# Two attention layers on one core: a head step reordered, projection sums moved, the last head cut finer, tail and prologue reordered

## The chip, the cores and the metric

One core of a Trainium2 chip runs the whole program. The metric is the device time of one execution in microseconds (us), the median of the runs shown. Engines are named as the profile names them: PE is TensorE (matmul), DVE is VectorE, ACT is ScalarE, POOL is GpSimd, SP is SyncE, which here only starts DMAs. PSUM is the memory that matmuls write; SBUF holds everything else on the core.

## The reference, cut to what matters

Eight images of 512 channels and 32x32 = 1024 positions go through two layers.

```python
# layer 0: group norm, 8 heads of 64 channels, projection, residual
xn = group_norm(x, norm_w, norm_b)
q, k, v = split(einsum('bchw,oc->bohw', xn, qkv_w).reshape(B * 8, 3 * 64, N), 3, axis=1)
attn = softmax(einsum('bct,bcs->bts', q * scale, k * scale), axis=-1)
h = einsum('bts,bcs->bct', attn, v).reshape(B, C, H, W)
x = einsum('bchw,oc->bohw', h, proj_w) + proj_b[None, :, None, None] + x
# layer 1: one wide head; q and k share weights
q = k = Wq @ x + bq
attention = softmax(q.T @ k, axis=-1)
x = gamma * ((Wv @ x + bv) @ attention.T) + x
```

## The kernel before, in words

**Split numbers.** Every operand of a matmul is held as a high part and a low part, and a product is three matmuls (high by high, high by low, low by high). A matmul takes 128 rows and 512 columns. So ACT makes a high part (an `ACTIVATE` that copies), and DVE makes the low part (a `TENSOR_TENSOR` that subtracts the high part).

**Order.** One image runs after the other. PE runs a loop over images (seven turns, the last image stands behind it): `image`, then `prologue` of the next image. The order on each engine is the order of the code, written out by hand; semaphores tie the engines. Each PSUM area has a pair of semaphores, `filled` (PE has written it) and `drained` (its reader is done), and each use of an area waits until the use before it is drained (`wait_free`).

**PSUM areas.** `s0` and `s1` (two banks of 1024 columns) take the scores of even and odd tiles, `acc` takes the output of a head, and `misc` is cut in two halves of 512, `m0` and `m1`. `m0` takes the query and key products, the row of maxima (`row`, a transpose) and the projection sums; `m1` takes the products for the row maxima, two in turn for each step.

**A head** has eight steps j = 0 to 7, one for each tile of 128 keys. On PE a step of the old kernel is: the first half of a max product for a later head (`max_part(..., only=0)`, into `m1`), the scores of the *next* tile (4 matmuls into `s0` or `s1`), a unit of work (`unit(first)`: 3 matmuls of a query/key product or of a projection sum), attention of this tile by the high part of the exponentials (`head_pv_hi`, 4 matmuls), with the second half of the max product among them, attention of the tile before by the low part (`head_pv_lo`, 2 matmuls), and a second unit. Max products run 11 steps ahead (`MAX_AHEAD`), so they end in step 4 of head 6. At j = 5 the row of maxima of the next head is transposed into `m0`.

On ACT a step is the exponential of the next tile rounded high into `eh` (`e_hi`), then the exponential in full, in place in PSUM (`e_full`). At j = 5, from head 1 on, a copy of the head before (`head_hi`) stands in front of the exponential of tile 6. On DVE a step is the maximum over the first max half (`TENSOR_REDUCE`, drains `m1`), the low part of the exponentials (`el`, drains `s0` or `s1`), and the maximum over the second half. The order at j = 5 puts both maxima ahead of `el`.

**Heads 0 to 6** are divided by their denominators on POOL; DMAs spread the denominators and bring the inverses back. **The last head** (7) takes its queries by halves and is divided on DVE, in `normalise_piece`: a reciprocal and a multiply on 64 rows of `acc`. ACT and POOL then split each piece (`tail_hi`, `tail_lo`).

**Projection sums.** `project_first` sums the first four heads' share for eight blocks (m, n) in `m0`, and `add_proj` on DVE adds each to `x_mid`. `project_last` does the other four heads (p = 2 and p = 3) behind the last head, into `m0`, `m1`, `s0`, `s1`; `add_out` on DVE drains these, then `mid_lo_part` makes low parts of the sum, and layer 1 starts with `project_g(0)`, which goes to `m0`.

**End of an image and prologue.** Layer 1 ends with the denominators of its second half in `s1`. DVE takes their reciprocal, then scales the outputs. The prologue of the next image makes the values (`v`, 12 matmuls each, into `s0` and `s1` in turn), the first query/key products, and eleven max products; `v` 1 needs `s1`.

Of the kernel before, what the change touches and what calls it, by code (L numbers as in the profile page):

```python
# [37 lines left out]
    ("max", 0, 6), ("max", 0, 7), ("v", 6), ("row", 0), ("max", 1, 0), ("v", 7), ("max", 1, 1), ("max", 1, 2),  # L38
# [77 lines left out]
def psum_uses():  # L116
# [10 lines left out]
    for what in PROLOGUE:  # L127
        add(what)
# [29 lines left out]
DVE_LINKS = 9  # L158
# [28 lines left out]
def attention_kernel(nc, x, wqk, wv, wv1, wp, wq1, pb, norm_w, norm_b, bv1, bq1, gamma, group, ident, out):  # L187
    with ExitStack() as ctx:
# [30 lines left out]
        w_p_0 = sb("w_p", [P, 2, C], F32R)  # L219
        w_qk = [sb(f"w_qk{i}", [P, 2, KT, P], F32R) for i in range(2)]  # L220
# [35 lines left out]
        tail_scaled, tail_hi, tail_lo = sem("tail_scaled"), sem("tail_hi"), sem("tail_lo")  # L256
# [63 lines left out]
        w_p = [w_p_0[:], chunk(3), w_p_0[:], x_r[:, 0, :]]  # L320
# [16 lines left out]
        def _(sp):  # L337
# [99 lines left out]
            def image(b, image_x, image_out, next_x):  # L437
                for h in range(HEADS):
# [19 lines left out]
                    if h == 6:  # L458
                        wait_filled(b, ("proj", KT - 1, 1))
                        load_wp(2)  # L460
                        load_wp(3)
                    if h == LAST:
                        load_wv(v1_hl)
                if next_x is not None:
                    wait_filled(b, ("out", KT - 1, 1))
                    sp.dma_start(x_in[:], next_x).then_inc(x_loaded, 16)
                    load_wp(0)
                    wait_filled(b, ("g", 1))
                    load_wqk(0)
# [11 lines left out]
            load_wp(0)  # L481
            sp.wait_ge(wv_out, 16)
# [13 lines left out]
        def _(pool):  # L496
# [22 lines left out]
            def image(b, last):  # L519
# [10 lines left out]
                for i, c in enumerate(PIECES):  # L530
# [22 lines left out]
        def _(act):  # L553
# [55 lines left out]
            def prologue(im, steps):  # L609
                for what in steps:  # L610
                    if what[0] == "v":
                        split_v(im, what[1], 0)
# [20 lines left out]
            def image(b, last):  # L633
# [18 lines left out]
                for h in range(HEADS):  # L652
                    for j in range(ST):
# [16 lines left out]
                        if h == LAST and j in (5, 6):  # L670
                            tail_hi_piece(j - 5)
# [6 lines left out]
                tail_hi_piece(2)  # L678
                mid_hi_part(0, 0)
                tail_hi_piece(3)  # L680
# [27 lines left out]
                for i in range(NH * ST):  # L708
# [22 lines left out]
        def _(dve):  # L731
# [103 lines left out]
            def prologue(im, steps):  # L835
                for what in steps:
                    if what[0] == "v":
# [23 lines left out]
            def image(b, last):  # L861
# [41 lines left out]
                for h in range(HEADS):  # L903
                    for j in range(ST):
                        maximum = max_of(h, j)
                        if h == 6 and 2 <= j <= 5:
                            add_proj(2 + (j - 2) // 2, (j - 2) % 2)
# [13 lines left out]
                        if h in (4, 5) and j >= 6:  # L921
                            add_proj(h - 4, j - 6)
                        if h == LAST and j in (4, 5):
# [106 lines left out]
        def _(pe):  # L1030
# [111 lines left out]
            def prologue(im, steps):  # L1142
                pe.wait_ge(norm_lo, (im + 1) * KT)
                for what in steps:
                    if what[0] == "v":
                        if steps is FIRST_PROLOGUE and what[1] == 0:
                            pe.wait_ge(w_split, KT + 1)
                        project_v(im, what[1], 0)
                    if what[0] == "qk":
# [9 lines left out]
            def image(b, last_image):  # L1159
# [29 lines left out]
                def project_first(m, n, p):  # L1189
# [4 lines left out]
                    if m == 0 and n == 0:  # L1194
                        pe.wait_ge(wp_loaded, 16 * (b * KT + p + 1))
# [5 lines left out]
                def project_last(m, n, p):  # L1201

                    what = ("out", m, n)
                    if p == 2:
                        wait_free(b, what)
                    if m == 0 and n == 0:
                        pe.wait_ge(wp_loaded, 16 * (b * KT + p + 1))
                        pe.wait_ge(h_lo, 1 + b * LAST + min(2 * p + 2, LAST))
                    if m == 0 and p == 3:
                        pe.wait_ge(tail_lo, b * len(PIECES) + 2 * (n + 1))  # L1210
# [10 lines left out]
                for h in range(HEADS):  # L1221
                    for j in range(ST):
                        i = h * ST + j
                        maximum = max_of(h, j)
                        first, second = units(h, j)
                        if maximum:
# [12 lines left out]
                        if j:  # L1239
# [156 lines left out]
```

## Time and profile before

| | before |
|---|---|
| median of 3 runs (lowest to highest) | 3099.09 us (3098.91 to 3102.44) |
| the profiled execution's own time | 3099.15 us |
| its span, first to last instruction | 3097.3 us |
| PE busy, matmuls | 2945.3 us (95%), 12456 |
| DVE busy | 2129.3 us (69%) |
| ACT busy | 1736.0 us (56%) |
| POOL busy | 419.7 us (14%) |
| DMA, mean over the span | 61 GB/s |
| mean granted PE clock | 0.991 |

PE busy divided by its matmuls is 0.236 us; back to back they start 0.23 us apart, though each is shown 0.39 to 0.41 us long, since they overlap. The profiled time is 1.85 us longer than the span, for start and end outside the program's instructions. An image takes some 381 us.

### The profile page before, as it was taken

How to read it: one execution, taken by the hardware profiler on the slowest of the kernel's cores; microseconds unless marked ns; L12 is line 12 of the kernel's file. 1: busy time of each engine (PE TensorE's matmuls, PEld its weight loads, DVE VectorE, ACT ScalarE, POOL GpSimd, SP SyncE). 2: the span in 40 equal slices, each digit the busy share in tenths (PEclk: the TensorE clock that was granted, in tenths of full speed). 3: DMA queues.
4: the chain of work that ended last, by engine and by line, in shares of the span. 5: the costliest groups of instructions: out<-in, count | busy, mean ns of one | idle time of the engine just before them, and what ended most of it. 6: DMA issues, size and time to landing. Idle time of an engine off the chain costs nothing.

```text
span 3097.3 us, 39463 instructions
## 1 busy us (share of the span) xinstructions
PE 2945.3 (95%) x12456; PEld 2319.9 (75%) x12456; DVE 2129.3 (69%) x2815; ACT 1736.0 (56%) x2211; POOL 419.7 (14%) x245
## 2 busy tenths in 40 slices
PE   3999999999999999999999999999999999999998
PEld 3777777777777777777777778777787777777776
DVE  4776667766677766777667776577766777577773
ACT  3676436764367743766437664377643766347653
POOL 2011110110101101112011110111110111101111
PEclk8999999999999999999999999999999999999999
DMA  7111211111111111111112111121211212112110
GB/s 266 58 49 42 99 48 53 49 61 70 49 56 45 62 69 49 55 46 62 69 49 69 35 59 69 49 72 32 88 46 43 76 39 89 42 45 67 33 46 28
DMA packets 67473, 188.05 MB, mean 61 GB/s; under 512 B 22256, under 2 KB 23088, under 8 KB 64688
## 3 DMA queue, kind: packets, MB, share of 16 engines
q1 hardware_dynamic: 67248, 185.21, 18.0%
q8 instruction: 122, 2.00, 0.3%
q14 instruction: 103, 0.84, 0.1%
HBM read 138.81 MB, written 28.02 MB: 54 GB/s over the span
## 4 chain that ended last, share of the span: by engine, by line
PE 82%; DVE 7%; issue 5%; ACT 3%; DMA 1%; POOL 1%; SPq 0%; DVEq 0%; ACTq 0%; POOLq 0%
PE ps_s L1120 8%; PE ps_s L1121 8%; PE ps_misc L1104 7%; PE ps_acc L1168 6%; PE ps_acc L1169 6%; PE ps_acc L1179 6%; PE ps_misc L1054 6%; PE ps_misc L1056 5%; PE ps_misc L1055 5%; PE ps_s L1054 3%; PE ps_s L1056 3%; PE ps_s L1055 3%; PE ps_misc L1308 2%; PE ps_misc L1309 2%; PE ps_misc L1324 2%
## 5 line engine op out<-in xcount | busy, mean ns | idle before, releaser
L597 ACT ACTIVATE eh<-ps_s 128x1024 fp32r<-128x1024 f32 (+1 forms) x640 | 601.5, 940 | 730.5 <-PE ps_s L1121 727.3
L827 DVE TENSOR_REDUCE mx_half<-ps_misc 128x1 f32<-128x512 f32 x960 | 654.0, 686 | 362.6 <-PE ps_misc L1104 354.9
L872 DVE TENSOR_TENSOR el<-ps_s,eh 128x1024 fp32r<-128x1024 f32 (+1 forms) x640 | 710.1, 1110 | 268.9 <-PE ps_acc L1324 165.8
L600 ACT ACTIVATE ps_s<-ps_s 128x1024 f32<-128x1024 f32 (+1 forms) x640 | 596.0, 931 | 0.0
L1168 PE MATMUL ps_acc<-eh,vh 128*128 128x512 f32 x1024 | 406.1, 397 | 3.6 <-ACT hf L637 2.8
L1169 PE MATMUL ps_acc<-eh,vl 128*128 128x512 f32 x1024 | 402.6, 393 | 0.0
L1120 PE MATMUL ps_s<-q_hh,k_hl 128*128 128x512 f32 x896 | 362.6, 405 | 25.3 <-DVE el L872 25.1
L1121 PE MATMUL ps_s<-q_lm,k_h 65*128 65x512 f32 x896 | 358.1, 400 | 0.0
L1179 PE MATMUL ps_acc<-el,vh 128*128 128x512 f32 x1024 | 313.2, 396 | 0.0
L1104 PE MATMUL ps_misc<-k_hl,q_hh 128*128 128x512 f32 x704 | 279.0, 409 | 20.5 <-issue 17.5
L575 ACT ACTIVATE vh<-ps_s 128x512 fp32r<-128x512 f32 x128 | 76.4, 598 | 336.4 <-PE ps_s L1056 336.4
L1054 PE MATMUL ps_misc<-xh,w_qk 128*128 128x512 f32 x576 | 230.5, 400 | 11.3 <-DVE xl L786 9.4
L1168 PEld LDWEIGHTS ps_acc<-eh,vh 128*128 128x128 f32 x1024 | 194.3, 190 | 50.6 <-issue 9.5
L1120 PEld LDWEIGHTS ps_s<-q_hh,k_hl 128*128 128x128 f32 x896 | 170.3, 190 | 77.6 <-DVE el L872 36.1
L1056 PE MATMUL ps_misc<-xh,w_qk 128*128 128x512 f32 x576 | 227.6, 395 | 0.0
L1055 PE MATMUL ps_misc<-xl,w_qk 128*128 128x512 f32 x576 | 227.2, 394 | 0.0
L1169 PEld LDWEIGHTS ps_acc<-eh,vl 128*128 128x128 f32 x1024 | 194.0, 189 | 44.2
L1179 PEld LDWEIGHTS ps_acc<-el,vh 128*128 128x128 f32 x1024 | 188.0, 188 | 43.4
L1054 PE MATMUL ps_s<-w_v,xh 128*128 128x512 f32 x512 | 202.0, 395 | 18.2 <-DVE vl L805 16.4
L1055 PE MATMUL ps_s<-w_v,xh 128*128 128x512 f32 x512 | 200.5, 392 | 0.0
L1056 PE MATMUL ps_s<-w_v,xl 128*128 128x512 f32 x512 | 200.2, 391 | 0.0
L1121 PEld LDWEIGHTS ps_s<-q_lm,k_h 65*128 65x128 f32 x896 | 171.0, 191 | 33.8
(160 smaller groups left out, 4630.0 us busy)
## 6 DMA issues: line engine op xcount, KB each, us to landing
w_qk<-qk_hl SPq DMA_DIRECT2D x70, 512.0 KB, 3.6
w_v<-v_hl SPq DMA_DIRECT2D x15, 2048.0 KB, 8.6
x_in<-in_x SPq DMA_DIRECT2D x8, 2048.0 KB, 9.1
x_mid<-in_x SPq DMA_DIRECT2D x8, 2048.0 KB, 10.3
out<-x_mid SPq DMA_DIRECT2D x16, 1024.0 KB, 4.4
k_h<-k_hl SPq DMA_DIRECT2D x48, 256.0 KB, 3.4
w_p<-p_hl SPq DMA_DIRECT2D x16, 512.0 KB, 4.1
x_r<-rden_row SPq DMA_DIRECT2D x32, 256.0 KB, 3.4
```

The source lines that it names most:

```text
L597: nc.scalar.activation(eh[i % 2][:, 0:width], src, ACT.Exp, scale=scale).then_inc(e_hi, 1)
L600: nc.scalar.activation(src, src, ACT.Exp, scale=scale).then_inc(e_full, 1)
L827: drain(nc.vector.reduce_max(mx_half[h % 2][:, t, n : n + 1], misc(pair), AX_X), what)
L872: nc.vector.tensor_tensor(el[i % 2][:, 0:width], src, eh[i % 2][:, 0:width].bitcast(F32), ALU.subtract).then_inc(emptied, 1)
L1054: nc.tensor.matmul(ps, w_high, m_high, start=start, stop=False)
L1055: nc.tensor.matmul(ps, w_high, m_low, start=False, stop=False)
L1056: return nc.tensor.matmul(ps, w_low, m_high, start=False, stop=stop)
L1120: nc.tensor.matmul(ps, k_hl[s][:, keys], q_hh[s][:, half(n)], start=True, stop=False)
L1121: return nc.tensor.matmul(ps, k_h1[h % 2][0 : D + 1, keys], q_lm[s][0 : D + 1, half(n)], start=False, stop=True)
L1168: nc.tensor.matmul(bank["acc"][:, half(n)], head_v(vh, h, key), moving, start=key == 0, stop=False)
L1169: last = nc.tensor.matmul(bank["acc"][:, half(n)], head_v(vl, h, key), moving, start=False, stop=False)
L1179: last = nc.tensor.matmul(bank["acc"][:, half(n)], head_v(vh, h, key), el[i % 2][:, half(a)], start=False, stop=key == ST - 1,)
```

## The change

- In the steps j = 6 that carry a max product (heads 0 to 5), `head_pv_hi` of tile 6 is issued first, before the max product and the scores of tile 7.
- The eight blocks of `project_first` move from steps 5 to 7 of heads 4 and 5 and steps 1 to 4 of head 6 to steps 6 and 7 of head 5 and steps 0 to 4 and 6 of head 6. Each block's two units now stand in one step.
- The last head's first half is divided in four pieces of 128 columns (steps 4 to 7) in place of two of 256; the second half stays two pieces of 256. The low part of the last piece moves from POOL to DVE.
- `project_last(0, 0, 2)` and `(1, 0, 2)` move from steps 6 and 7 of the last head to steps 4 and 5; the sums of p = 2 for `s0`, `s1` and the order behind the last head change. Weights for p = 2 get a buffer of their own and are loaded with those for p = 0.
- In the prologue one max product moves ahead of the row of maxima, and `v` 7 is cut in two halves (`va`, `vb`) with a max product between them.
- At the end of an image ACT copies the denominators from `s1` to SBUF, and DVE takes the reciprocal from there.

```diff
-    ("max", 0, 6), ("max", 0, 7), ("v", 6), ("row", 0), ("max", 1, 0), ("v", 7), ("max", 1, 1), ("max", 1, 2),
+    ("max", 0, 6), ("max", 0, 7), ("v", 6), ("max", 1, 0), ("row", 0), ("va", 7), ("max", 1, 1), ("vb", 7), ("max", 1, 2),
...
-PIECES = tuple(slice(i * N // 4, (i + 1) * N // 4) for i in range(4))
+FIRST_PIECES = 4
+PIECES = tuple(slice(i * P, (i + 1) * P) for i in range(FIRST_PIECES)) + (slice(HALF, 3 * N // 4), slice(3 * N // 4, N))
+PROJECT_AT = {
+    (5, 6): ("proj", 0, 0), (5, 7): ("proj", 0, 1), (6, 0): ("proj", 1, 0), (6, 1): ("proj", 1, 1),
+    (6, 2): ("proj", 2, 0), (6, 3): ("proj", 2, 1), (6, 4): ("proj", 3, 0), (6, 6): ("proj", 3, 1),
+}
...
-    if h in (4, 5):
-        first = {6: ("proj", h - 4, 0, 1), 7: ("proj", h - 4, 1, 1)}.get(j, first)
-        second = {5: ("proj", h - 4, 0, 0), 6: ("proj", h - 4, 1, 0)}.get(j, second)
-    if h == 6 and 1 <= j <= 4:
-        what = ("proj", 2 + (j - 1) // 2, (j - 1) % 2)
+    if (h, j) in PROJECT_AT:
+        what = PROJECT_AT[h, j]
         first, second = (*what, 0), (*what, 1)
...
@@ ACT, behind the loop over the tiles of layer 1 @@
+                wait_filled(b, ("den", 1))
+                nc.scalar.activation(hf[:, half(0)], bank["s1"][:, half(0)], ACT.Copy).then_inc(drained["s1"], 1)
...
@@ DVE: heads @@
-                        if h == 6 and 2 <= j <= 5:
-                            add_proj(2 + (j - 2) // 2, (j - 2) % 2)
+                        before = divmod(h * ST + j - 1, ST)
+                        if before in PROJECT_AT:
+                            add_proj(*PROJECT_AT[before][1:])
...
-                        if h == LAST and j in (4, 5):
+                        if h == LAST and j >= 4:
                             if j == 4:
                                 dve.wait_ge(pv_done, 1 + b * TILES + LAST * ST + ST // 2)
                             normalise_piece(j - 4)
@@ DVE: tail @@
-                normalise_piece(2)
+                normalise_piece(4)
                 add_out(0, 0)
-                normalise_piece(3)
+                normalise_piece(5)
+                add_out(1, 0)
+                dve.wait_ge(tail_hi, (b + 1) * len(PIECES))
+                r, c = rows_of(LAST), PIECES[-1]
+                nc.vector.tensor_tensor(hl[0][r, c], hf[r, c], hh[0][r, c].bitcast(F32), ALU.subtract).then_inc(tail_end_lo, 1)
                 for n in range(NH):
-                    for m in range(1 - n, KT):
+                    for m in range(0 if n else 2, KT):
                         add_out(m, n)
                     for m in range(KT):
                         mid_lo_part(m, n)
...
-                wait_filled(b, ("den", 1))
-                nc.vector.reciprocal(hf[:, half(1)], bank["s1"][:, half(0)]).then_inc(drained["s1"], 1)
                 dve.wait_ge(drained["s1"], use(b, ("den", 1), done=1))
+                link(nc.vector.reciprocal(hf[:, half(1)], hf[:, half(0)]))
...
@@ PE: a step of a head @@
+                        if maximum and j == 6:
+                            head_pv_hi(h, j, 0)
+                            head_pv_hi(h, j, 1)
                         if maximum:
                             max_part(b, *maximum, only=0)
                         if i + 1 < HEADS * ST:
                             head_scores(b, *divmod(i + 1, ST))
                         unit(first)
-                        if maximum and first:
+                        if maximum and (first or j == 6):
                             max_part(b, *maximum, only=1)
-                        head_pv_hi(h, j, 0)
-                        if maximum and not first:
-                            max_part(b, *maximum, only=1)
-                        head_pv_hi(h, j, 1)
+                        if h == LAST and j == 4:
+                            head_pv_lo(h, j - 1)
+                        if not (maximum and j == 6):
+                            head_pv_hi(h, j, 0)
+                            if maximum and not first:
+                                max_part(b, *maximum, only=1)
+                            head_pv_hi(h, j, 1)
...
-                        if h == LAST and j >= ST - 2:
-                            project_last(j - (ST - 2), 0, 2)
+                        if h == LAST and j in (4, 5):
+                            project_last(j - 4, 0, 2)
+                project_last(2, 0, 2)
                 head_pv_lo(LAST, ST - 1)
+                for m, n in ((3, 0), (2, 1), (3, 1)):
+                    project_last(m, n, 2)
                 for m in range(KT):
-                    if m >= 2:
-                        project_last(m, 0, 2)
                     project_last(m, 0, 3)
-                for p in (2, 3):
-                    for m in range(KT):
-                        project_last(m, 1, p)
+                for m in range(2):
+                    project_last(m, 1, 2)
+                for m in range(KT):
+                    project_last(m, 1, 3)
```

How instructions stand on PE around step 6 of head 2, before the change (`ps_misc` here is `m1`, `el` with `s0_drained` belongs to tile 4, `eh` to tile 6; the names in brackets are the semaphores waited for, and `REGISTER_ALU` only computes such a wait):

```order
L1179 MATMUL ps_acc<-el,vh 128x512 [waits s0_drained]
L1179 MATMUL ps_acc<-el,vh 128x512
L1043 REGISTER_ALU
L1104 MATMUL ps_misc<-k_hl,q_hh 128x512 [waits m1_drained]
L1043 REGISTER_ALU
L1120 MATMUL ps_s<-q_hh,k_hl 128x512 [waits s1_drained]
...
L1165 REGISTER_ALU
L1168 MATMUL ps_acc<-eh,vh 128x512 [waits e_hi]
L1169 MATMUL ps_acc<-eh,vl 128x512
L1043 REGISTER_ALU
L1104 MATMUL ps_misc<-k_hl,q_hh 128x512 [waits m1_drained]
```

And after it:

```order
L1197 MATMUL ps_acc<-el,vh 128x512 [waits s0_drained]
L1197 MATMUL ps_acc<-el,vh 128x512
L1183 REGISTER_ALU
L1186 MATMUL ps_acc<-eh,vh 128x512 [waits e_hi]
...
L1118 MATMUL ps_misc<-k_hl,q_hh 128x512 [waits m1_drained]
L1057 REGISTER_ALU
L1134 MATMUL ps_s<-q_hh,k_hl 128x512 [waits s1_drained]
...
L1057 REGISTER_ALU
L1118 MATMUL ps_misc<-k_hl,q_hh 128x512 [waits m1_drained]
L1197 MATMUL ps_acc<-el,vh 128x512 [waits s1_drained]
```

The four `eh` matmuls with their wait for `e_hi` now stand ahead of both max products and of the wait for `s1`; between the first max product and the one of step 7 there are seven matmuls where there were eleven. DVE's order at this place is the same in both.

DVE at the start of the tail before the change (`hf<-ps_acc` is a piece of the last head, `x_mid<-...` is `add_out`):

```order
L898 RECIPROCAL hf<-ps_acc 64x256 [waits pv_done]
L867 REGISTER_ALU
L899 TENSOR_TENSOR hf<-ps_acc,hf 64x256 [waits dve_step]
L792 REGISTER_ALU
L932 TENSOR_TENSOR x_mid<-ps_misc,x_mid 128x512 [waits m0_filled]
L898 RECIPROCAL hf<-ps_acc 64x256
L867 REGISTER_ALU
L899 TENSOR_TENSOR hf<-ps_acc,hf 64x256 [waits dve_step]
L932 TENSOR_TENSOR x_mid<-ps_misc,x_mid 128x512 [waits m1_filled]
```

And after it:

```order
L910 RECIPROCAL hf<-ps_acc 64x256 [waits pv_done]
L879 REGISTER_ALU
L911 TENSOR_TENSOR hf<-ps_acc,hf 64x256 [waits dve_step]
L804 REGISTER_ALU
L943 TENSOR_TENSOR x_mid<-ps_misc,x_mid 128x512 [waits m0_filled]
L910 RECIPROCAL hf<-ps_acc 64x256
L879 REGISTER_ALU
L911 TENSOR_TENSOR hf<-ps_acc,hf 64x256 [waits dve_step]
L943 TENSOR_TENSOR x_mid<-ps_misc,x_mid 128x512 [waits m1_filled]
L956 REGISTER_ALU
L958 TENSOR_TENSOR hl<-hf,hh 64x256 [waits tail_hi]
```

The two wide pieces and the first two `add_out` stand as they did, and one subtraction (`hl<-hf,hh`) has come in behind them.

## Rows read from the trace of the kernel before

**Rows 1.** Who TensorE (PE) waited for, whole run: total us, times, longest.

```profile
PE ps_s L1120 <- DVE el L872: 30.2, 40, 1.2
PE ps_misc L1104 <- issue: 17.5, 6, 3.1
```

**Rows 2.** Timeline of PE, image 4, head 3, steps 6 and 7: start us, us, operation, count, [idle before].

```profile
1725.91 0.41 PE L1104 MATMUL ps_misc<-w_v 128*128 128x512 f32 x1
...
1726.95 0.50 PE L1120 MATMUL ps_s<-q_hh,k_hl 128*128 128x512 f32 x1 [0.63 <-DVE el L872]
...
1729.64 0.50 PE L1104 MATMUL ps_misc<-w_v 128*128 128x512 f32 x1
```

**Rows 3.** Timeline of DVE (VectorE), same stretch.

```profile
1725.07 0.69 DVE L827 TENSOR_REDUCE mx_half<-ps_misc 128x1 f32<-128x512 f32 x1 [0.52 <-PE ps_misc L1104]
1725.68 1.22 DVE L872 TENSOR_TENSOR el<-ps_s,eh 128x1024 fp32r<-128x1024 f32 x1
...
1727.72 1.22 DVE L872 TENSOR_TENSOR el<-ps_s,eh 128x1024 fp32r<-128x1024 f32 x1 [0.22 <-ACT ps_s L600]
1728.89 0.69 DVE L827 TENSOR_REDUCE mx_half<-ps_misc 128x1 f32<-128x512 f32 x1
```

**Rows 4.** Timeline of ACT (ScalarE), same stretch.

```profile
1722.98 1.01 ACT L600 ACTIVATE ps_s<-ps_s 128x1024 f32<-128x1024 f32 x1
...
1724.66 1.06 ACT L642 ACTIVATE x_r<-hf 64x1024 fp32r<-64x1024 f32 x1
1725.63 1.00 ACT L597 ACTIVATE eh<-ps_s 128x1024 fp32r<-128x1024 f32 x1
```

**Rows 5.** PE groups by line, 1751:1797 us (heads 4 and 5): count, busy, mean ns, idle before.

```profile
L1054 PE MATMUL ps_misc<-hh,w_p 128*128 128x512 f32 x4 | 2.0, 495 | 1.8 <-ACT row L593 1.7
```

**Rows 6.** PE groups by line, 1797:1802 us (head 5 to 6).

```profile
L1104 PE MATMUL ps_misc<-k_hl,q_hh 128*128 128x512 f32 x3 | 1.3, 426 | 0.3 <-DVE mx_half L827 0.3
...
L1168 PE MATMUL ps_acc<-eh,vh 128*128 128x512 f32 x2 | 0.9, 441 | 0.1
```

**Rows 7.** Timeline of PE, head 6, steps 6 and 7.

```profile
1822.05 0.61 PE L1179 MATMUL ps_acc<-el,vh 128*128 128x512 f32 x2
1822.71 0.47 PE L1120 MATMUL ps_s<-q_hh,k_hl 128*128 128x512 f32 x1
```

**Rows 8.** Timeline of PE, last head and tail.

```profile
1841.02 0.50 PE L1120 MATMUL ps_s<-q_hh,k_hl 128*128 128x512 f32 x1 [1.25 <-DVE el L872]
...
1852.82 0.50 PE L1054 MATMUL ps_misc<-x_r,w_p 128*128 128x512 f32 x1 [1.24 <-DVE x_mid L932]
...
1857.72 0.39 PE L1054 MATMUL ps_misc<-xh,w_qk 128*128 128x512 f32 x1
```

**Rows 9.** Timeline of DVE, tail.

```profile
1846.86 1.75 DVE L898 RECIPROCAL hf<-ps_acc 64x256 f32<-64x256 f32 x1 [1.26 <-PE ps_acc L1179]
...
1856.28 1.28 DVE L932 TENSOR_TENSOR x_mid<-ps_misc,x_mid 128x512 f32<-128x512 f32 x2
```

**Rows 10.** Timeline of PE, prologue of the next image.

```profile
1571.36 0.50 PE L1054 MATMUL ps_s<-w_v,xh 128*128 128x512 f32 x1 [0.26 <-DVE hf L1009]
...
1602.89 0.39 PE L1056 MATMUL ps_s<-w_v,xl 128*128 128x512 f32 x1
...
1604.55 0.39 PE L1054 MATMUL ps_s<-w_v,xh 128*128 128x512 f32 x1
...
1609.52 0.49 PE L1054 MATMUL ps_misc<-xh,w_qk 128*128 128x512 f32 x1 [0.25 <-DVE mx_half L827]
```

**Rows 11.** Timeline of DVE, end of the image.

```profile
1567.95 3.36 DVE L1009 RECIPROCAL hf<-ps_s 128x512 f32<-128x512 f32 x1 [3.14 <-PE ps_s L1321]
```

**Rows 12.** ACT groups by line, shapes apart: its copy of one denominator bank.

```profile
L706 ACT ACTIVATE hf<-ps_s 128x512 f32<-128x512 f32 x8 | 4.7, 591 | 0.0
```

**Rows 13.** Windows: us, busy time of each engine, granted PE clock, DMA.

```profile
1614.00:1619.00 5.00, 5.00 (x13) 3.84 (x13) 2.52 (x3) 1.94 (x2) 0.00 (x0) 0.50 0.01 3
1839.00:1842.00 3.00, 1.75 (x8) 1.15 (x7) 2.90 (x4) 2.46 (x4) 2.46 (x2) 1.00 0.08 33
```

More of the change, by code:

```diff
@@ L127, in psum_uses @@
     for what in PROLOGUE:
-        add(what)
+        if what[0] != "vb":
+            add(("v", what[1]) if what[0] == "va" else what)
     add(("s", 0, 0))
@@ L157 @@
 START_LINKS = 5
-DVE_LINKS = 9
+DVE_LINKS = 12
 def pair_of(what):
@@ L219, in attention_kernel @@
         w_p_0 = sb("w_p", [P, 2, C], F32R)
+        w_p_2 = sb("w_p2", [P, 2, C], F32R)
         w_qk = [sb(f"w_qk{i}", [P, 2, KT, P], F32R) for i in range(2)]
@@ L255, in attention_kernel @@
         g_hi, max_ready, row_back = sem("g_hi"), sem("max_ready"), sem("row_back")
-        tail_scaled, tail_hi, tail_lo = sem("tail_scaled"), sem("tail_hi"), sem("tail_lo")
+        tail_scaled, tail_hi, tail_lo, tail_end_lo = (
+            sem(n) for n in ("tail_scaled", "tail_hi", "tail_lo", "tail_end_lo")
+        )
         v_hi, mid_hi, mid_lo = sem("v_hi"), sem("mid_hi"), sem("mid_lo")
@@ L467, in image @@
                     load_wp(0)
+                    load_wp(2)
                     wait_filled(b, ("g", 1))
@@ L481, in _ @@
             load_wp(0)
+            load_wp(2)
             sp.wait_ge(wv_out, 16)
@@ L529, in image @@
                 r = rows_of(LAST)
-                for i, c in enumerate(PIECES):
+                for i, c in enumerate(PIECES[:-1]):
                     pool.wait_ge(tail_hi, b * len(PIECES) + i + 1)
@@ L610, in prologue @@
                 for what in steps:
-                    if what[0] == "v":
+                    if what[0] in ("v", "vb"):
                         split_v(im, what[1], 0)
@@ L669, in image @@
                             copy_head(h)
-                        if h == LAST and j in (5, 6):
+                        if h == LAST and j >= 5:
                             tail_hi_piece(j - 5)
@@ L676, in mid_hi_part @@
                     nc.scalar.activation(xh[:, m, half(n)], x_mid[:, m, half(n)], ACT.Copy).then_inc(mid_hi, 1)
-                tail_hi_piece(2)
+                tail_hi_piece(3)
+                tail_hi_piece(4)
                 mid_hi_part(0, 0)
-                tail_hi_piece(3)
+                tail_hi_piece(5)
                 for m in range(1, KT):
@@ L836, in prologue @@
                 for what in steps:
-                    if what[0] == "v":
+                    if what[0] in ("v", "vb"):
                         split_v_lo(im, what[1], 0)
@@ L920, in image @@
                             lo_qk(b, h + 2, j // 4)
-                        if h in (4, 5) and j >= 6:
-                            add_proj(h - 4, j - 6)
-                        if h == LAST and j in (4, 5):
+                        if h == LAST and j >= 4:
                             if j == 4:
@@ L1148, in prologue @@
                         project_v(im, what[1], 0)
+                    if what[0] == "va":
+                        project_v(im, what[1], 0, range(KT // 2))
+                    if what[0] == "vb":
+                        project_v(im, what[1], 0, range(KT // 2, KT))
                     if what[0] == "qk":
@@ L1203, in project_last @@
                     what = ("out", m, n)
-                    if p == 2:
+                    if p == 2 and (n == 0 or m < 2):
                         wait_free(b, what)
                     if m == 0 and n == 0:
-                        pe.wait_ge(wp_loaded, 16 * (b * KT + p + 1))
+                        pe.wait_ge(wp_loaded, 16 * (b * KT + (2 if p == 2 else KT)))
                         pe.wait_ge(h_lo, 1 + b * LAST + min(2 * p + 2, LAST))
                     if m == 0 and p == 3:
-                        pe.wait_ge(tail_lo, b * len(PIECES) + 2 * (n + 1))
+                        pe.wait_ge(tail_lo, b * (len(PIECES) - 1) + FIRST_PIECES + n)
+                    if m == 0 and p == 3 and n:
+                        pe.wait_ge(tail_end_lo, b + 1)
                     last = project_pair(out_bank(m, n), p, m, n, p == 2, p == 3)
@@ L1230, in image @@
                         unit(first)
-                        if maximum and first:
+                        if maximum and (first or j == 6):
                             max_part(b, *maximum, only=1)
-                        head_pv_hi(h, j, 0)
-                        if maximum and not first:
-                            max_part(b, *maximum, only=1)
-                        head_pv_hi(h, j, 1)
+                        if h == LAST and j == 4:
[5 more added lines that the diff above has]
+                            head_pv_hi(h, j, 1)
                         if j == 5 and h < LAST:
                             max_row(b, h + 1)
-                        if j:
+                        if j and (h, j) != (LAST, 4):
                             head_pv_lo(h, j - 1)
```

8 lines of the change are left out of this document (3 added, 5 removed).

## The prediction

> **What bounds the kernel now.** I began with the table of busy times: TensorE (PE) is busy 95% of the span, so only its idle stretches can be won, and whatever makes it wait longer is lost. Next came the list of what PE waits for, then the timelines of PE, VectorE (DVE) and ScalarE (ACT) at the places that the change touches, in image 4 (of 0 to 7); the other images repeat them. The longest entry is scores waiting for DVE's low part `el`, 30.2 us in 40 waits [rows 1]. One such wait stands in step 6 of heads 0 to 3 (0.63 us, [rows 2]) and one in the last head (1.25 us, [rows 8]); 32 x 0.63 + 8 x 1.25 = 30.2 accounts for all of it.
>
> A wait costs more than its bracket. The last matmul before it is drawn 0.40 us long where the next could start after 0.23, so 0.17 is added, and the first matmul after it is drawn 0.50 in place of 0.40 [rows 2], so another 0.10: bracket + 0.27 in all.
>
> **Step 6 of heads 0 to 5** is where the sum is decided. Take head 3. PE comes to step 6 at 1725.91 [rows 2]. In the old order the max product starts there, and the scores wait until `el` of tile 5 ends (1725.68 + 1.22 = 1726.90, [rows 3]) and start 0.05 later. The change puts `head_pv_hi` of tile 6 here, which needs ACT's high exponential of tile 6. That is late as well: ACT has the copy of the head before ahead of it, and ends it at 1725.63 + 1.00 = 1726.63 [rows 4]. So PE now waits 0.77 us before the attention, where it waited 0.63 + 0.17 before the scores. The wait is not filled, it is exchanged for another.
>
> What is late next is the max product, and behind it DVE. Four attention matmuls take 0.33 + 3 x 0.23 = 1.02 from 1726.68, so the first max product starts at 1727.70, and is done some 0.45 later, at 1728.15. DVE ended `el` of tile 5 at 1726.90 and must now idle until then, since the maximum stands ahead of `el` of tile 6 in its order. From there: maximum 0.61 (the spacing of 1725.07 and 1725.68, [rows 3]), `el` of tile 6 1.17 (1727.72 to 1728.89), second maximum 0.69, release 0.05: 1728.15 + 0.61 + 1.17 + 0.69 + 0.05 = 1730.67. Only then is `m1` free for the max product of step 7. Before, that product started at 1729.64 [rows 2], and it already hung on this chain (1728.89 + 0.69 + 0.05 = 1729.63). PE has the same twelve matmuls between 1725.91 and there in both orders, so the loss is 1730.67 - 1729.64 = **+1.0 us in each of heads 1, 2, 3**.
>
> Would DVE really stand still? It did for 0.52 us before the maximum at 1725.07 [rows 3], though the full exponential for the `el` behind it was ready at 1722.98 + 1.01 = 1723.99 [rows 4]. It kept its order there, so I take the +1.0; if it could pass the maximum, `el` of tile 6 would start as early as now, and the term would be about 0.
> The Trainium skill says the same (TensorE: Matmul & The Clock Gate, section "Architectural detail: the array is 16× 32×32, not 1× 128×128"): ACT and DVE queues are strict FIFO, and only TensorE may pull weight loads ahead. By that rule the term is +1.0, and the trace agrees, with its 0.52 us.
>
> Head 0 has no such copy on ACT, so PE starts the attention at once: 0.77 + 0.10 earlier than above, +1.03 - 0.87 = **+0.1**. Head 4 loses its projection units and becomes like head 3: from 1725.91 to 1730.67 there are 4.76 us for 12 x 0.23 = 2.76, an idle 2.0, and 0.1 for the restart. Head 5 keeps six projection matmuls in step 6, which cover the chain to step 7; it pays the wait for ACT alone, 0.77 + 0.10. Before, heads 4 and 5 waited for the row of maxima to leave `m0` and for `add_proj`: four waits, 1.8 us [rows 5], 1.8 + 4 x 0.27 = 2.9. Together 2.1 + 0.9 - 2.9 = **+0.1**.
>
> **Moved projection sums.** From head 5 to 6 PE waited twice, 0.1 for the copy of `acc` and 0.33 for a maximum [rows 6]; each now has three or more projection matmuls (0.69 us) in front, and `add_proj` (one DVE pass ahead of the maximum) fits into the five matmuls that follow a block: 2 x 0.27 + 0.43 = **-0.95**. In head 6 the scores started 0.66 after a pair of matmuls that takes 0.46 [rows 7]; six matmuls in step 6 cover that: 0.20 + 0.08 = **-0.3**.
>
> **Last head and tail.** Small pieces free DVE earlier for `el`, and two projection blocks (1.4 us) come ahead of the scores that waited 1.25 [rows 8], so that wait goes, and the matmuls behind it are done 1.4 us sooner. But the tail then runs into DVE. From the first wide piece behind the last accumulation DVE works without a hole up to the `add_out` that frees `m0` for layer 1: 1846.86 to 1856.28, 9.42 us [rows 9]. The 1.26 idle before it takes the fourth small piece (by halves of 1.75 and 0.43 about 1.2 to 1.3), so this run starts where it did, perhaps 0.2 earlier. It gains one subtraction, estimated at 0.4 from the 0.43 multiply of that size. So `m0` is free at 1846.7 + 9.42 + 0.4 + 0.68 + 0.05 = 1857.25, against a start of layer 1 at 1857.72 now [rows 8]; PE, being early, waits for it, and pays 0.10 to restart. The wait of 1.24 at 1852.82 stays, since it hangs on the same run. Of the 3.0 us that the two waits cost, 0.4 come back: **-0.4**.
>
> **Prologue, eight times.** PE took 1604.55 - 1602.89 = 1.66 us [rows 10] for four starts (0.92), since it waited for the row's input. A max product (0.46) now fills that: -0.8 with the restarts. The last wait, 0.25 + 0.27, is for a maximum that now has half a `v` (1.38 us) more time: -0.5. **-1.3** together.
>
> **End of an image, seven times.** `s1` is held through the reciprocal, from 1567.95 for 3.36 us [rows 11], and `v` 1 waits 0.26 for it [rows 10]. ACT, idle there, copies `s1` in 0.59 [rows 12], long before `v` 1 comes: 0.26 + 0.27 = **-0.53**. DVE's reciprocal and scalings start 0.64 later; the first product into `m0` comes another `v` behind, 2.8 us, so nothing waits. At the end of the program nothing covers the copy: **+0.6** once.
>
> **Sum.** Heads, 6 to 7 and tail: 3.0 + 0.1 + 0.1 - 0.95 - 0.3 - 0.4 = +1.55 an image, x 8 = +12.4. Prologue -1.3 x 8 = -10.4. `s1` -0.53 x 7 = -3.7. End +0.6. Together -1.1, on the profiled 3099.15: 3098.0; the median of the runs is 3099.09, the same within 0.1. **Forecast 3098 us, no change that can be told.** Some 0.2% (6 us) is what a measurement of this kernel can tell from none.
>
> Unknown costs: the step 6 term could be off by 0.2 in 32 places (6 us either way); the tail by 0.4 an image (3 us), if the 128-column operations cost more or less than half; the prologue by 0.2 (2 us). Behind each of the loop's six back jumps (3.1 us, "issue", [rows 1]) PE runs at half clock for a spell, 13 matmuls in 5.0 us rather than 3.0 [rows 13]; where the spells end may shift, 4 us either way at most. Not all go one way: about 10 us, 3087 to 3108.
>
> **Rivals.**
> - *The change does what its first line says:* step 6 covers its wait, and no new one comes. Then heads 0 to 3 win 0.63 + 0.27 = 0.9 each in place of losing, and heads 4 and 5 win their 2.9: -3.6 - 2.9 - 1.65 = -8.15 an image, -65 in all, with the rest 3099.15 - 65 - 13.5 = 3020. It asks that ACT be ready at 1725.91 and DVE need not wait for the max product; rows 3 and 4 speak against both. A half-way form, with ACT's wait but without DVE's, gives heads 0 to 3 about -0.9 together, heads 4 and 5 -1.1: -3.65 an image, 3056. Both forms 0.10, mostly the second.
> - *The clock falls.* In heads 1 to 4, step 6 now has two PE waits, 0.77 and about 1.0, some 2 us apart. If such a stretch is taken for idle, the next dozen matmuls run at the lower clock: 5.0/13 = 0.385 in place of 0.23, 1.9 us a place, 32 places, +60: 3158. From four places on it outweighs all that the change wins. For it: after the 3.1 us back jump the granted clock was 0.50, that is 1.2 GHz of 2.4 [rows 13]. Against it: with a wait of 1.25 in 3 us, PE busy 1.75, it stayed at 1.00 [rows 13]. Chance 0.08. The Trainium skill has a rule that bears on it (the same page, section "A second HAM failure mode: psum-queue depth-cycling"): many short idles between groups of matmuls can also throttle; by it this rival comes true, and no row here shows a fall after short waits.
> - *The back jump eats the prologue's gain:* the 3.1 us of idle "issue" behind the prologue [rows 1] may end at something fixed in time rather than last a fixed while; then what PE wins between the image's end and there, 10.4 + 3.7, it idles away at the jump: -1.1 + 14.1 = +13, 3112. Chance 0.05.
>
> **Chances.** Forecast 0.77, itself spread over 3087 to 3108: of it 0.15 below 3092.9, 0.57 within 0.2%, 0.05 above 3105.3. With the rivals: faster 0.15 + 0.10 = 0.25; slower 0.05 + 0.08 + 0.05 = 0.18; same 0.57. The range 3087 to 3108 leaves the rivals outside, about 0.2 with the edges.
>
> **What the new profile would show.** Right: the waits of scores for `el` gone in heads 0 to 3 and in the last head; new waits of attention for `eh` (0.6 to 0.8 us, heads 1 to 5) and of max products for DVE's maxima (about 0.8 to 1.0, heads 0 to 4); waits for the row of maxima gone; `project_g` waiting for `add_out`; the wait for the reciprocal gone. Wrong: no wait of the max product in step 7, then 3056 or less; or a granted clock under 0.99, then well above 3108; or the start of layer 1 without a wait, then 1 us less for each image.

## The result, and the profile after

The changed kernel takes 3078.39 us (median of 4 runs, 3077.13 to 3078.56), the kernel before beside it 3100.77 (4 runs): ratio 0.9923, 95% interval 0.9906 to 0.9941. The forecast was 3098, the range 3087 to 3108: the time lies below the range. The profiled execution took 3078.55 us (span 3076.8), against 3099.15 before: 20.6 us less.

Where they went can be worked out from the starts of the matmuls in both traces, by adding up, over the eight images, the time from the first scores of tile 1 of one head to those of the next, and so on through the image:

| us over the run | before | after | difference | prediction |
|---|---|---|---|---|
| head 0 | 246.4 | 234.8 | -11.6 | +0.8 |
| heads 1 to 3 | 703.8 | 727.0 | +23.1 | +24 |
| heads 4 to 6 | 731.9 | 723.7 | -8.2 | -9.2 |
| head 7 and tail, to layer 1's first scores | 505.9 | 505.9 | -0.1 | -3.2 |
| layer 1 | 482.7 | 482.6 | -0.1 | 0 |
| end of layer 1 to the prologue's scores, 7 times | 281.4 | 272.9 | -8.5 | -9.3 |
| prologue's scores to the first in the loop, 7 times | 36.5 | 21.0 | -15.5 | -3.6 |

(Differences are of the unrounded sums.)

Two rows are far off, and they lie next to each other: the stretch that holds the loop's jump, and head 0 behind it.

The list of PE's waits after the change (total us, times, longest) answers to [rows 1]:

```profile
PE ps_misc L1118 <- DVE mx_half L839: 30.6, 40, 0.8
PE ps_acc L1186 <- ACT eh L606: 26.2, 40, 0.8
...
PE ps_misc L1068 <- DVE x_mid L943: 16.5, 15, 1.2
...
PE ps_misc L1118 <- issue: 6.3, 6, 1.2
```

The 40 waits of scores for `el` are gone, and in their place stand 40 of the attention for ACT's `eh` and 40 of the max product for DVE's maxima, as the working said. What it did not say is the last line: the idle "issue" at the six back jumps fell from 17.5 us to 6.3.

The exchange in step 6 is plain in PE's timeline of head 3, image 4, which answers to [rows 2] (start us, us, operation, count, [idle before, and for whom]):

```profile
1713.83 0.50 PE L1186 MATMUL ps_acc<-eh,vh 128*128 128x512 f32 x1 [0.61 <-ACT eh L606]
...
1714.86 0.39 PE L1118 MATMUL ps_misc<-w_v 128*128 128x512 f32 x1
...
1717.77 0.50 PE L1118 MATMUL ps_misc<-w_v 128*128 128x512 f32 x1 [0.76 <-DVE mx_half L839]
```

and in DVE's, which answers to [rows 3]:

```profile
1712.83 1.22 DVE L884 TENSOR_TENSOR el<-ps_s,eh 128x1024 fp32r<-128x1024 f32 x1
1715.29 0.69 DVE L839 TENSOR_REDUCE mx_half<-ps_misc 128x1 f32<-128x512 f32 x1 [1.25 <-PE ps_misc L1118]
1715.90 1.21 DVE L884 TENSOR_TENSOR el<-ps_s,eh 128x1024 fp32r<-128x1024 f32 x1
1717.03 0.68 DVE L839 TENSOR_REDUCE mx_half<-ps_misc 128x1 f32<-128x512 f32 x1
```

DVE ends `el` of tile 5 at 1714.05 and stands idle for 1.25 us, until the max product is done that now comes after four attention matmuls; from there its chain takes until 1717.71, and PE's product of step 7 starts at 1717.77.

Now the jump. PE's timeline around it, first of the kernel before, where it goes on from the last line of [rows 10], then of the changed one (both at the end of image 3):

```profile
1609.86 0.40 PE L1055 MATMUL ps_misc<-xl,w_qk 128*128 128x512 f32 x1
1610.09 0.40 PE L1056 MATMUL ps_misc<-xh,w_qk 128*128 128x512 f32 x1
1613.54 0.79 PE L1104 MATMUL ps_misc<-k_hl,q_hh 128*128 128x512 f32 x1 [3.05 <-issue]
```

```profile
1599.32 0.40 PE L1068 MATMUL ps_misc<-xh,w_qk 128*128 128x512 f32 x1
1599.56 0.39 PE L1069 MATMUL ps_misc<-xl,w_qk 128*128 128x512 f32 x1
1599.79 0.40 PE L1070 MATMUL ps_misc<-xh,w_qk 128*128 128x512 f32 x1
1601.35 0.49 PE L1118 MATMUL ps_misc<-k_hl,q_hh 128*128 128x512 f32 x1 [1.16 <-issue]
```

The branch itself is an instruction of PE's sequencer. Its line in the view of one source line, before and after (duration in ns, least, median and most, then first and last start):

```profile
L1348 PEldq COMPARE_BRANCH  x7: 83/3635/3745, 469.1 to 2751.9; - x7
```

```profile
L1377 PEldq COMPARE_BRANCH  x7: 83/3548/3679, 467.2 to 2727.4; - x7
```

It takes some 3.6 us in both kernels (83 ns once, where the loop ends and it falls through). What differs is when PE comes to it. The records of this one jump:

```
                 branch starts   ends        matmuls that start meanwhile
before           1609.653        1613.372    2
after            1597.507        1601.186    10
```

In the old prologue the last projection block waits until 1609.47 for a maximum [rows 10]; behind that wait stand only three matmuls, so the branch's time lies bare. In the new one that wait is met early, the sequencer runs ahead while the matmuls queue, and of 3.6 us all but about 1.05 are covered.

What fills the 3.6 us can be read from the DMA records. In each of the 54 jumps taken (six in each of the nine kernels here whose PE has the loop) one transfer of 16 KB, marked `instruction`, starts 1.0 to 1.5 us after the branch and takes 1.0 to 1.5 us, and the branch ends 1.3 to 1.4 us after it. That fits a branch that waits for the code at the loop's head to be brought in again; no run changed the transfer itself. The Trainium skill (Advanced Engine Details and Errata, section "Control Flow Timing") gives a compare-and-branch about 108 ns; the one that falls through is near that (83 ns), the jump that is taken is not, and the measurement decides.

With the gap goes the half clock. The window behind the jump, which answers to the first of [rows 13] (us, busy time of PE, PEld, DVE, ACT and POOL, granted clock, DMA):

```profile
1601.30:1606.30 5.00, 4.95 (x22) 4.09 (x23) 3.26 (x5) 2.19 (x3) 0.00 (x0) 1.00 0.02 7
```

22 matmuls in 5 us where there were 13. Before, the granted clock was 0.50 for a spell behind each of the six jumps; after, it is 1.00 through the whole loop.

### The profile page after: what moved, and what is told of

It is laid out like the page before. It is cut to its first block, busy times and chain, and to the rows that moved or that the text cites. A ratio compares the mean times of both kernels' runs of the same rounds, so it can differ in the third digit from the quotient of the medians.

```text
span 3076.8 us, 39578 instructions
## 1 busy us (share of the span) xinstructions
PE 2926.9 (95%) x12456; PEld 2308.6 (75%) x12456; DVE 2133.4 (69%) x2855; ACT 1744.3 (57%) x2235; POOL 417.2 (14%) x253
## 4 chain that ended last, share of the span: by engine, by line
PE 81%; ACT 6%; issue 6%; DVE 5%; POOL 1%; DMA 1%; SPq 0%; ACTq 0%; DVEq 0%; POOLq 0%
PE ps_s L1134 7%; PE ps_s L1135 7%; PE ps_acc L1186 7%; PE ps_misc L1118 7%; PE ps_acc L1187 6%; PE ps_acc L1197 5%; PE ps_misc L1068 5%; PE ps_misc L1070 5%; PE ps_misc L1069 5%; PE ps_s L1068 3%; PE ps_s L1070 3%; PE ps_s L1069 3%; PE ps_misc L1337 2%; PE ps_misc L1338 2%; PE ps_acc L1353 2%
## 5 line engine op out<-in xcount | busy, mean ns | idle before, releaser
L1134 PE MATMUL ps_s<-q_hh,k_hl 128*128 128x512 f32 x896 | 356.1, 397 | 0.0
L1118 PEld LDWEIGHTS ps_misc<-k_hl,q_hh 128*128 128x128 f32 x704 | 131.9, 187 | 90.5 <-DVE mx_half L839 55.0
```

The costliest lines, as they stand in the source:

```text
L1118: last = nc.tensor.matmul(ps, q_hh[s][:, t * P : (t + 1) * P], k_hl[s][:, half(n)], start=True, stop=True)
L1134: nc.tensor.matmul(ps, k_hl[s][:, keys], q_hh[s][:, half(n)], start=True, stop=False)
```

## The experiments

**Theory A:** the gap at the jump, and with it the clock, hangs on how many matmuls PE still has queued when it issues the branch, and so on where its last wait stands. **Rival B:** another part of the change, or where the loop's code lies, made it short.

The kernel before, run beside each set of runs, had medians from 3098.97 to 3101.87 us, so some 3 us between runs of different sets say nothing by themselves.

**One: the changed kernel with the old prologue.**

```
-    ("max", 0, 6), ("max", 0, 7), ("v", 6), ("max", 1, 0), ("row", 0), ("va", 7), ("max", 1, 1), ("vb", 7), ("max", 1, 2),
+    ("max", 0, 6), ("max", 0, 7), ("v", 6), ("row", 0), ("max", 1, 0), ("v", 7), ("max", 1, 1), ("max", 1, 2),
```

> The changed kernel with the old order of the prologue, all else as changed. Theory A (PE's branch back to the loop's head takes about 3.6 us in either kernel; in the old prologue PE issues it only after its last wait, with three matmuls left to run, in the new one 2.7 us of matmuls ahead; the longer idle then brings the half clock): idle before the loop's first matmul back to 3.05 us (from 1.16), a half-clock spell at each of six jumps. Price: 8.4 us for the prologue's own waits + 6 x 1.9 = 11.4 for the gap + about 15 for the half clock: 3078.4 + 35 = 3113, range 3108 to 3118. Rival B (the gap is short for another reason: another part of the change, or where the loop's code lies): 3078.4 + 8.4 = 3087, gap 1.2, granted clock 1.00 throughout the loop.

Measured: 3114.27 us (ratio to before 1.0044, 1.0027 to 1.006). Idle at the jumps 16.8 us in six, granted clock 0.50 behind each:

```profile
PE ps_misc L1118 <- issue: 16.8, 6, 3.0
```

Theory A holds to about a microsecond.

**Two: the kernel before with the new prologue.** The same edit the other way round, with what PE does for `va` and `vb`.

```
-    ("max", 0, 6), ("max", 0, 7), ("v", 6), ("row", 0), ("max", 1, 0), ("v", 7), ("max", 1, 1), ("max", 1, 2),
+    ("max", 0, 6), ("max", 0, 7), ("v", 6), ("max", 1, 0), ("row", 0), ("va", 7), ("max", 1, 1), ("vb", 7), ("max", 1, 2),
...
+                    if what[0] == "va":
+                        project_v(im, what[1], 0, range(KT // 2))
+                    if what[0] == "vb":
+                        project_v(im, what[1], 0, range(KT // 2, KT))
```

> The kernel before with the new order of the prologue alone. Theory A: the gap at the jumps falls to 1.2 us and the half clock goes: 3099.1 - 8.4 - 11.4 - 15 = 3064, range 3060 to 3069. Rival B: gap 3.05 and half clock stay, 3099.1 - 8.4 = 3091.

Measured: 3067.45 us (0.9893, 0.9876 to 0.9909), idle at the jumps 8.3 us in six, clock 1.00 throughout the loop:

```profile
PE ps_misc L1105 <- issue: 8.3, 6, 1.5
```

The prologue alone brings more than the whole change did.

These two move rows as well as the wait. The next two touch the wait alone.

**Three: one more wait before the jump.**

```
                 head_scores(im, 0, 0)
+                wait_free(im, ("s", 0, 1))
                 qk_part(im, 2, 0, 0)
```

> The changed kernel with one wait line more: in the prologue PE already waits, ahead of the last three matmuls before the jump, for the bank that its first scores in the loop wait for anyhow (VectorE frees it about 0.1 us after PE comes there). No instruction but this wait is added or moved. Theory A: the branch is issued about 2 us later, the gap goes from 1.16 to about 3.0, the half clock comes back: 3078.4 + 7 x 0.3 + 6 x 1.9 + (10 to 15) = 3102 to 3107. Rival B (the row order of the prologue itself, or code layout, sets the gap): only the wait's own 0.3 x 7, 3080 to 3081.

Measured: 3105.84 us (median of 10 runs; 1.002, 1.001 to 1.0029). PE's timeline and the window behind the jump:

```profile
1613.09 0.49 PE L1068 MATMUL ps_misc<-xh,w_qk 128*128 128x512 f32 x1 [0.19 <-DVE vl L817]
...
1617.34 0.79 PE L1118 MATMUL ps_misc<-k_hl,q_hh 128*128 128x512 f32 x1 [3.29 <-issue]
```

```profile
1617.00:1622.00 5.00, 4.66 (x11) 3.70 (x12) 2.24 (x3) 1.94 (x2) 0.00 (x0) 0.50 0.01 3
```

A wait of 0.19 us, which stands in PE's order a few instructions later anyway, costs 27 us over the run (2 of them the wait itself, 0.3 in each image), because it stands on the wrong side of the jump.

**Four: the mirror image, on the kernel before.** PE runs the same matmuls in the same order; only the jump is issued ahead of the wait.

```
                 head_scores(im, 0, 0)
-                qk_part(im, 2, 0, 0)
...
+                qk_part(b, 2, 0, 0)
                 for h in range(HEADS):
                     for j in range(ST):
```

> The kernel before with the last three matmuls of the prologue, and the wait ahead of them, written as the first three of the loop's body instead: PE runs the same matmuls in the same order, only the jump now lies ahead of the wait. Theory A: the branch is issued while some 10 matmuls are still queued, idle at the jump falls to 1.0 to 1.3 us, no half clock: 3099.1 - 6 x 2.4 - 15 = 3070, range 3065 to 3077, with none of the other parts of the change. Rival B: the jump costs 3.05 wherever it lies: 3099, within 4.

Measured: 3074.01 us (0.9915, 0.9899 to 0.9932), as fast as the changed kernel (4 us less), with nothing of the change in it. At the jump, behind it, and the branch:

```profile
1599.29 0.50 PE L1054 MATMUL ps_misc<-xh,w_qk 128*128 128x512 f32 x1 [1.17 <-issue]
```

```profile
1599.00:1604.00 5.00, 4.71 (x20) 3.88 (x21) 3.48 (x4) 3.13 (x4) 0.00 (x0) 1.00 0.03 8
```

```profile
L1348 PEldq COMPARE_BRANCH  x7: 83/3515/3825, 466.5 to 2724.4; - x7
```

The branch still takes 3.5 us, but 10 or 11 matmuls start in that time instead of 2. In the table of sections only head 0 (234.4) and the stretch with the jump (22.9) differ from the kernel before by more than 0.6 us. Runs three and four together settle it for theory A.

**Five: the old order of step 6, all else as changed.**

```
-                        if maximum and j == 6:
-                            head_pv_hi(h, j, 0)
-                            head_pv_hi(h, j, 1)
                         if maximum:
...
-                        if maximum and (first or j == 6):
+                        if maximum and first:
                             max_part(b, *maximum, only=1)
...
-                        if not (maximum and j == 6):
-                            head_pv_hi(h, j, 0)
-                            if maximum and not first:
-                                max_part(b, *maximum, only=1)
-                            head_pv_hi(h, j, 1)
+                        head_pv_hi(h, j, 0)
+                        if maximum and not first:
+                            max_part(b, *maximum, only=1)
+                        head_pv_hi(h, j, 1)
```

> The changed kernel with the old order of step 6 in every head; the moved projection sums, the prologue and the tail stay. If the new order costs what the prediction's working says (a wait for ACT's high part, then DVE's chain late for step 7), heads 1 to 3 give back 1.0 us each, head 4, which no longer has projection matmuls there, the same 1.1, head 0 0.2, head 5 (six projection matmuls in step 6) 0.4 to 0.9: 4.7 to 5.2 an image, 38 to 42 in all: 3038, range 3034 to 3045, and waits of scores for the low part are back (40 of 0.6 us). Rival: PE is held back in these heads by ACT's or DVE's whole load, and a head's time returns in another wait: 3065 to 3080.

Measured: 3046.93 us (0.9824, 0.9808 to 0.9841), 31.5 less than the changed kernel and just above the range. By heads, over the run: heads 1 to 3 727.0 to 704.7, head 4 243.1 to 234.8, head 0 234.8 to 234.1, head 5 249.3 to 249.6. So the price in heads 0 to 4 is the one worked out; head 5 gives nothing back, which I had put at 3 to 7 us: there the old order waits for `el` again, and that wait costs what the wait for `eh` did:

```profile
PE ps_s L1134 <- DVE el L884: 30.4, 48, 0.6
```

That is 48 times, in heads 0 to 5, not 40.

**Six: the new order of step 6 with ACT's copy of the head before moved behind tile 6's exponentials.** If the new order fails only because `eh` is late, take away what makes it late.

```
-                        if h and j == 5:
+                        if h == LAST and j == 5:
                             head_hi(h - 1)
...
                             head_exp_full(i + 1)
+                        if 0 < h < LAST and j == 5:
+                            head_hi(h - 1)
```

> The changed kernel with ACT's copy of the head before (1.0 us) put behind the exponentials of tile 6 instead of ahead of them, in heads 1 to 6. By the prediction's working the attention of step 6 then waits no more (0.6 to 0.77 + 0.1), and the max product, DVE's chain and the product of step 7 all come 0.7 to 0.87 earlier: 40 places, 28 to 35 us: 3044 to 3050, the waits for the high part gone, those for the maxima (0.8) still there. Rival: the chain that makes step 7 wait starts elsewhere (DVE's order or ACT's load); the wait for the maxima grows by what the other loses: 3074 to 3080.

Measured: 3040.07 us (0.9803, 0.9787 to 0.9819), 38.3 less than the changed kernel, 0.96 in each of 40 places and some 4 us more than expected. The waits for `eh` are gone and those for the maxima unchanged:

```profile
PE ps_misc L1120 <- DVE mx_half L841: 30.6, 40, 0.8
```

Everything behind the attention simply comes earlier. So DVE's chain starts with the max product and nothing before it, as the prediction's sum had it. With this one copy moved, the new order is faster than the old order was with the copy in its old place (3046.93), and all of that in head 5 (249.6 to 242.3). What the old order would gain by moving the copy was not run, so how much of these 7 us is the order's is open.

**Seven: PE's loop written out.**

```
-            with pe.Fori(0, B - 1) as b:
+            for b in range(B - 1):
```

> The changed kernel with PE's loop over the images written out (the other engines keep theirs): no jump is left on PE. If the idle of 1.0 to 1.16 us left at each of six jumps is what the branch's 3.6 us exceed the queued matmuls by, it goes with 0.2 for the restart: 6 x 1.25 = 7.5, 3071, range 3069 to 3073. Rival: the code must be brought in either way, and straight code stalls PE as well: 3076 or more.

Measured: 3073.4 us (0.9908, 0.9892 to 0.9925), 5.0 less, just above the range. The stretch with the jump fell from 21.0 to 13.1 us, but head 0 grew from 234.8 to 241.1. PE, then DVE where the jump was:

```profile
1599.16 0.50 PE L1118 MATMUL ps_misc<-k_hl,q_hh 128*128 128x512 f32 x1 [0.75 <-DVE mx_half L839]
```

```profile
1595.74 1.21 DVE L837 TENSOR_REDUCE mx_half<-ps_acc 128x2 f32<-128x1024 f32 x1
1598.42 0.69 DVE L839 TENSOR_REDUCE mx_half<-ps_misc 128x1 f32<-128x512 f32 x1 [1.46 <-issue]
```

DVE was idle for "issue" 1.46 us: it has a jump of its own, which PE's had covered. Its branch stands in the records at 1595.33, 3.1 us ahead of the maximum at 1598.42, the first of the next turn.

**Eight: five and seven together.**

> The old order of step 6 and PE's loop written out, all else as changed. If the two prices add: 3078.4 - 40 - 7.5 = 3031, range 3027 to 3038. If the branch and the order of step 6 share a cause, less than the sum of the two single runs.

Measured: 3042.37 us (0.981, 0.9793 to 0.9826). The single gains are 31.5 and 5.0, together 36.5; measured 36.0. They add; the time lies above the range because my sum took both from their forecasts, and five and seven had each fallen short.

**Nine: six, and three projection matmuls from the end of step 7 to the end of step 6.**

```
-    if j == ST - 1 and h + 3 < HEADS:
+    if j == ST - 2 and h + 3 < HEADS:
         second = ("qk", h + 3, 0, 0)
```

> ACT's copy moved as in the run before, and besides the three projection matmuls for head h+3, which stood at the end of step 7, put at the end of step 6 (heads 0 to 4). What is left of step 6's price is the max product of step 7 waiting 0.76 us for DVE's chain, 40 times. If that wait is fixed by DVE and PE merely comes too early, three matmuls (0.69) in front of it fill it but for 0.1, and step 7 runs as before and ends three matmuls sooner: 40 x (0.69 to 0.95) = 28 to 38, 3040 - 33 = 3007, range 3002 to 3013. Rival: the three matmuls at step 7's end cover another wait (the copy of the head on ACT ends 1.5 us before the next head's attention, DVE's chain of step 7 some 0.2 us before the next max product), and the time returns there: 3030 to 3040.

Measured: 3012.69 us (0.9723, 0.9707 to 0.9739), 27.4 less than six, 0.68 in each of 40 places. The wait for the maxima is gone from the list of PE's waits, where 0.2 us of another is left:

```profile
PE ps_acc L1120 <- DVE mx_half L839: 0.2, 1, 0.2
```

**Ten: nine, with the loops of PE, DVE and ACT written out.** On each of the three:

```
-            with dve.Fori(0, B - 1) as b:
+            for b in range(B - 1):
                 image(b, False)
```

> The same, with the loops of PE, DVE and ACT written out. With PE's loop alone written out PE then waited 0.75 us in each image for DVE, whose own jump had left it idle for 1.46 us. If that is the jump of DVE showing once PE's is gone, this run gains the whole 6 x (1.1 + 0.2) = 8 us on the run beside it. Rival: the wait is not the jump's (DVE is late by its work): 1 to 3 us only.

Measured: 2997.44 us (0.9672, 0.9656 to 0.9688), 3.3% less than the kernel before and 15.3 less than nine, where 8 was expected. PE no longer waits for DVE behind the old place of the jump, so that wait came of the jumps that this run wrote out; that it was DVE's and not ACT's is read from DVE's idle in run seven, since the two were not tried apart. The stretch with the jump gives 7.6 us (20.7 to 13.1), about what was expected; the other 7 lie inside the images, where a head is mostly 0.1 shorter (28.57 where it took 28.71) and takes as long as in the last image, which stands outside the loop in every kernel. With PE's loop alone written out, heads 1 to 4 became at most 0.05 shorter each. Why code in a loop is slower away from the jump was not tried.

## Why the prediction was wrong

The step that failed is the one put among the unknown costs: behind the back jumps "where the spells end may shift, 4 us either way at most". It took the 3.1 us of "issue" as a fixed price, and only asked where the spells of half clock end. In truth the branch takes 3.6 us and lies bare only as far as PE's queue runs dry, and the prologue's new order, which I priced for its own waits alone, moved PE's last wait away from the branch. Measured: 11.2 us of gap (17.5 to 6.3) and 0.7 of slower matmuls at once behind it; in head 0 12.6 us of half clock (the 11.6 of the table and the 1.0 that head 0 lost to step 6, 8 x 0.13, read from the first and last image, which no jump precedes). Together 24.5, where the sum had 0. Without it the time would have been 3078.4 + 24.5 = 3103, inside the range.

The sign was in the trace of before: [rows 1] names the releaser "issue", that is nobody, and [rows 10] end with a wait three matmuls ahead of the gap. I read both and did not put them together. The third rival, that the gap ends at something fixed in time, was nearer to the matter than the sum, with the sign reversed.

Point by point:

- **Step 6, heads 1 to 3:** right: +1.0 each, by both waits as worked out, 23.1 measured for 24; removal gave back 22.3 (run five), and taking away the ACT wait 0.87 to 1.0 a place (run six). DVE does keep its order: it idled 1.25 us, and for the last 0.45 of them `el` of tile 6 lay ready (ACT had ended its exponential at 1714.84) and was not taken.
- **Head 0:** +0.13 measured for +0.1 (the working's own difference, 1.03 - 0.87, is 0.16).
- **Heads 4 to 6, projection sums moved:** -8.2 for -9.2, right in the sum.
- **Last head and tail:** predicted -0.4 an image, measured 0. DVE's run from the first wide piece starts 21.24 us after head 7's tile 1 scores (21.31 before), so only 0.07 earlier, not 0.2, and it takes 10.77 to the release of `m0` rather than 10.15: the subtraction that was added (0.46 until the next operation starts) and what lies around it cost 0.6, not 0.4. PE, early now, waits for it:

```profile
1839.72 0.50 PE L1068 MATMUL ps_misc<-x_r,w_p 128*128 128x512 f32 x1 [1.04 <-DVE x_mid L943]
...
1844.58 0.49 PE L1068 MATMUL ps_misc<-xh,w_qk 128*128 128x512 f32 x1 [1.18 <-DVE x_mid L943]
```

  The first is the wait that I said would stay, the second the new one; PE's 1.4 us of head start is idled away here.
- **Prologue and `s1`:** -12 for -14.1 (8.5, and 0.52 x 7 for the wait that stood behind the scores, at the prediction's price); the first image's prologue, priced at -1.3, gained 0.4, all of it behind its scores (these start at 92.60, before at 92.59; those of the next tile at 94.47, before at 94.90).
- **The clock falls in step 6:** it did not. Two waits of 0.6 to 0.8 us, some 3 us apart, in heads 1 to 4 left the granted clock at 1.00. The Trainium skill (TensorE: Matmul & The Clock Gate, section "A second HAM failure mode: psum-queue depth-cycling") has short idles between groups of matmuls throttle the array; no fall came of these 64 waits here.

## What to carry to other kernels

An idle stretch whose releaser is "issue" at a loop's end is not a fixed price: see how many matmuls are queued when the engine reaches its branch, and keep the last wait of the body well ahead of the jump, or write the work that waits as the first of the next turn. When a step is moved ahead of a wait, ask whether what it needs is itself late, and move that first: the new order of step 6 cost 31 us with ACT's copy in front of the exponentials, and 38 came back when the copy alone was moved behind them. What is won at one engine's jump can end at the next engine's: of PE's jump written out 5.0 us came where 7.5 were expected, with PE waiting 0.75 for DVE in its place.

## What the hardware did that was not expected

- A taken back jump of PE costs 3.3 to 3.9 us in each of these kernels, the one that falls through 83 ns; up to 11 matmuls start meanwhile if no wait stands in front. One 16 KB transfer marked `instruction` lies inside each of these jumps.
- The granted clock went with the idle at the jump: behind each of the 18 jumps with 2.62 to 3.29 us of idle (before, runs one and three) it was 0.50 for a spell, and behind none of the 36 with 0.80 to 1.54 (after, runs two, four, five, six and nine).
- With the jumps of PE, DVE and ACT written out, an image took about 1 us less away from the jump as well; the cause is open.
